# One-core convolution kernel: first pointwise convolution written out, work for TensorE in the last dense step, shared last depthwise tiles, portions, shorter chains

## What was changed

The last dense step issues 13 further matmuls whose results nobody reads (`idle`). The c1 loops are written out: 8 instead of 9 of the 36 tiles go to DVE, 24 instead of 21 tiles get their bias by a matmul (three of them before the input is quantised), and DVE folds ACT's tiles two at a time, after its own next tile. The first input portion is 2 of 3 cuts of a batch. In `rescale`, the scale comes by a shorter sequence. DVE moves two of the four last depthwise tiles from PSUM itself, and the others are folded by 1024 or 512 columns rather than read again with an accumulator. The first inputs of c2 and c3 are quantised in smaller portions, `last_scale` is computed behind the first of c3, and the very last output half is done as two quarters.

```diff
+            def idle(count):
+
+                for _ in range(count):
+                    nc.tensor.matmul(sums_ps[:, 0], keep.w_q[:, 0:NP], keep.minus_zero[:], start=True, stop=True,
+                                     skip_group_check=True)
...
+                    pe.wait_ge(keep.made, MADE)
+                    pe.wait_ge(st_done, p * 2 + (1 + GRANT))
+                    idle(5)
                     stage3(p, 1)
+                    idle(2)
+                    pe.wait_ge(st_done, p * 2 + (2 + GRANT))
+                    idle(5)
+                    pe.wait_ge(sum_done, p * 2 + 2)
+                    idle(1)
...
-            with act.Fori(0, NG // 2) as k:
-                for j in C1_ACT:
-                    act.wait_ge(c1_done, k * C1_TILES + (j + 1))
-                    if j in C1_OFFSET:
-                        nc.scalar.activation(c1_tile(by_two, k, j), c1_slot(ps, j), ACT.Relu).then_inc(c1_out, 1)
-                    else:
-                        nc.scalar.activation(c1_tile(by_two, k, j), c1_slot(ps, j), ACT.Relu,
-                                             bias=w1_bias[:, bass.ts(k * 2 + c1_group(j), 1)]).then_inc(c1_out, 1)
+            for n in C1_ACT:
+                act.wait_ge(c1_done, n + 1)
+                if n in C1_OFFSET:
+                    nc.scalar.activation(c1_tile(by_tile, n), c1_slot(ps, n), ACT.Relu).then_inc(c1_out, 1)
+                else:
+                    nc.scalar.activation(c1_tile(by_tile, n), c1_slot(ps, n), ACT.Relu,
+                                         bias=w1_bias[:, n // 6:n // 6 + 1]).then_inc(c1_out, 1)
...
+            for b in (0, 2):
+                act.wait_ge(c2_done, (NG - 1) * NB + (b + 1))
+                for h in range(2):
+                    at = slice(HALF * h, HALF * h + HALF)
+                    nc.scalar.activation(I[:, NG - 1, b, at], ps[:, 2 * b + h], ACT.Relu,
+                                         bias=keep.w2_bias[:, NG - 1:NG]).then_inc(c2_last, 1)
+                act.wait_ge(c2_last_dve, b // 2 + 1)
+                nc.scalar.activation(I[:, NG - 1, b + 1, 0:PX], I[:, NG - 1, b + 1, 0:PX], ACT.Relu).then_inc(c2_relu, 1)
+            act.wait_ge(c2_relu, 2)
...
-            link(nc.vector.memset(c1_most[:], 0.0))
             rescale(0, between=keep_w1_bias)
 
-            for b in range(NB - 1):
-                nc.vector.tensor_scalar(xq[:, b, :], fields[:, b], sc[:, 0, 3:4], IN_BF16,
+            for cuts in (slice(0, 2), slice(2, 6), slice(6, 9)):
+                nc.vector.tensor_scalar(x_cuts[:, cuts], f_cuts[:, cuts], sc[:, 0, 3:4], IN_BF16,
...
-            with dve.Fori(0, NG // 2) as k:
-                since = 0
-                for n, j in enumerate(C1_DVE):
-                    dve.wait_ge(c1_done, k * C1_TILES + (j + 1))
-                    nc.vector.tensor_scalar(c1_tile(by_two, k, j), c1_slot(ps, j), 0.0, 0.0, ALU.max, ALU.max,
-                                            accum_out=c1_peak[:, bass.ts(k * len(C1_DVE) + n, 1)])\
-                        .then_inc(c1_out_dve, 1)
-
-                    until = C1_ACT.index(j + 1) if n < len(C1_DVE) - 1 else len(C1_ACT)
-                    for i in range(since, until):
-                        dve.wait_ge(c1_out, k * len(C1_ACT) + (i + 1 + GRANT))
-                        dve.wait_ge(c1_folded, k * len(C1_ACT) + (max(i - 1, 0) + GRANT))
-                        most = c1_most[:, i % 2]
-                        nc.vector.tensor_tensor(out=most, in0=most, in1=c1_tile(by_two, k, C1_ACT[i]),
-                                                op=ALU.max).then_inc(c1_folded, 1)
-                    since = until
-            dve.wait_ge(c1_out_dve, NG // 2 * len(C1_DVE) + GRANT)
-            dve.wait_ge(c1_folded, NG // 2 * len(C1_ACT) + GRANT)
+            def fold_pair(i):
+
+                dve.wait_ge(c1_out, 2 * i + 2)
+                if i == 1:
+                    nc.vector.tensor_tensor(out=c1_most[:], in0=c1_pair(by_tile, 0), in1=c1_pair(by_tile, 1),
+                                            op=ALU.max).then_inc(c1_folded, 1)
+                else:
+                    dve.wait_ge(c1_folded, i - 1)
+                    nc.vector.tensor_tensor(out=c1_most[:], in0=c1_most[:], in1=c1_pair(by_tile, i),
+                                            op=ALU.max).then_inc(c1_folded, 1)
+
+            since = 1
+            for m, n in enumerate(C1_DVE):
+                until = sum(pair[1] < n - 2 for pair in C1_PAIRS)
+                for i in range(since, until):
+                    fold_pair(i)
+                since = max(since, until)
+                dve.wait_ge(c1_done, n + 1)
+                nc.vector.tensor_scalar(c1_tile(by_tile, n), c1_slot(ps, n), 0.0, 0.0, ALU.max, ALU.max,
+                                        accum_out=c1_peak[:, m:m + 1]).then_inc(c1_out_dve, 1)
+            for i in range(since, len(C1_PAIRS)):
+                fold_pair(i)
+            for n in range(2):
+                dve.wait_ge(c1_out, len(C1_ACT) - 1 + n)
+                dve.wait_ge(c1_folded, len(C1_PAIRS) - 1)
+                nc.vector.tensor_tensor(out=c1_most[:, n], in0=c1_most[:, n],
+                                        in1=by_tile[:, C1_ACT[n - 2]], op=ALU.max).then_inc(c1_folded, 1)
...
+            def quantise_halves():
+
+                two = 2 * FIELD
+                for at, ready in ((slice(0, two), q2_first), (slice(two, SLOT), q2_ready)):
+                    for b in range(2):
+                        nc.vector.tensor_scalar(q2[:, 0, b, at], I[:, 0, b, at], sc[:, 1, 3:4], ZERO,
+                                                ALU.mult, ALU.add).then_inc(ready, 1)
...
-                    nc.vector.tensor_scalar(I[:, g, b, 0:PX], I[:, g, b, 0:PX], 0.0, 0.0, ALU.max, ALU.max,
-                                            accum_out=c2_peak[:, b:b + 1]).then_inc(c2_peaks, 1)
-
-            quantise(0, 0)
+                    dve.wait_ge(c2_folded, g * NB + ((b - 1 if b < 2 else b) + GRANT))
+                    most = c2_most[:, b % 2 if b < 2 else 0]
+                    nc.vector.tensor_tensor(out=most, in0=most, in1=I[:, g, b, 0:PX],
+                                            op=ALU.max).then_inc(c2_folded, 1)
+                    if b == 1:
+                        dve.wait_ge(c2_folded, g * NB + (2 + GRANT))
+                        link(nc.vector.tensor_tensor(out=c2_most[:, 0], in0=c2_most[:, 0], in1=c2_most[:, 1],
+                                                     op=ALU.max))
+
+            def take_last(b):
+
+                dve.wait_ge(c2_done, (NG - 1) * NB + (b + 1))
+                nc.vector.tensor_scalar(I[:, NG - 1, b, 0:PX], ps[:, 2 * b:2 * b + 2].rearrange("p k n -> p (k n)"),
+                                        keep.w2_bias[:, NG - 1:NG], 0.0, ALU.add, ALU.max,
+                                        accum_out=c2_peak[:, b // 2:b // 2 + 1]).then_inc(c2_last_dve, 1)
+
+            def fold_first():
+
+                dve.wait_ge(c2_last, 2)
+                dve.wait_ge(c2_folded, (NG - 1) * NB + GRANT)
+                link(nc.vector.tensor_tensor(out=c2_most[:, 0], in0=c2_most[:, 0], in1=I[:, NG - 1, 0, 0:PX],
+                                             op=ALU.max))
+                link(nc.vector.tensor_tensor(out=c2_most[:, 1, 0:HALF], in0=c2_most[:, 0, 0:HALF],
+                                             in1=c2_most[:, 0, HALF:PX], op=ALU.max))
+
+            def fold_third():
+
+                most = c2_most[:, 1, 0:HALF]
+                for h in range(2):
+                    dve.wait_ge(c2_last, 3 + h)
+                    link(nc.vector.tensor_tensor(out=most, in0=most,
+                                                 in1=I[:, NG - 1, 2, HALF * h:HALF * h + HALF], op=ALU.max))
+                link(nc.vector.tensor_tensor(out=c2_most[:, 0, 0:HALF // 2], in0=most[:, 0:HALF // 2],
+                                             in1=most[:, HALF // 2:HALF], op=ALU.max))
+                link(nc.vector.tensor_reduce(c2_peak[:, 2:3], c2_most[:, 0, 0:HALF // 2], AX.X, ALU.max))
...
+                for mine in (slice(0, 2), slice(2, 5)) if b == 0 else (slice(0, 4),):
+                    nc.vector.tensor_scalar(Iq[:, mine, b, 0:PX], I[:, mine, b, 0:PX], sc[:, 2, 3:4], ZERO,
+                                            ALU.mult, ALU.add).then_inc(q3_ready, 1)
+                if b == 0:
+                    dve.wait_ge(scaled, 3)
+                    nc.vector.tensor_tensor(out=last_scale[:], in0=sc[:, 2, 2:3], in1=keep.w_scale[:, 2:3],
+                                            op=ALU.mult).then_inc(scale_read, 1)
+                    dve.wait_ge(scale_read, 1)
...
+            def offset(n):
+                for h in range(2):
+                    nc.tensor.matmul(c1_slot(ps, n)[:, h], w_q[:, NP * (n // 6):NP * (n // 6) + NP],
+                                     minus_zero[:, 0:CUT], start=True, stop=False, skip_group_check=True)
+
+            for n in C1_AHEAD:
+                offset(n)
```

(173 more changed lines are left out.)

60 lines of the change are left out of this document (25 added, 35 removed).

## The computation

```python
def _fake_quant(x, bits):
    qmax = 2.0 ** (bits - 1) - 1.0
    scale = jnp.maximum(jnp.max(jnp.abs(x)) / qmax, 1e-08)
    y = x / scale
    yq = jnp.clip(y + jax.lax.stop_gradient(jnp.round(y) - y), -qmax - 1.0, qmax)
    return yq * scale
...
x1 = relu(conv2d(x, w1, b1, 2, 2))                      # x: (16, 32, 32, 32)
x2 = relu(conv2d(concat((x, x1), 1), w2, b2, 2, 2))
x3 = relu(conv2d(concat((x, x1, x2), 1), w3, b3, 2, 2))
x4 = relu(conv2d(concat((x, x1, x2, x3), 1), w4, b4, 2, 2))
fea = relu(concat((x, x1, x2, x3, x4), 1))
fea = einsum('ij,bcjk,lk->bcil', H, fea, H)
x = conv2d(fea, w6, b6, 1, 1) + x
...
out = relu(_qconv(x, w1))                               # 1x1, 32 -> 192 planes
out = relu(_qconv(out, w2, padding=1, groups=PLANES))   # 3x3 depthwise
out = _qconv(out, w3)                                   # 1x1, 192 -> 32
return out + x
```

## Where the time went without the edit

| | |
|---|---|
| time, median of 3 runs | 394.29 us (392.97 to 395.1) |
| profiled execution: its own time | 394.38 us |
| profiled execution: its span | 392.6 us |
| mean granted TensorE clock | 0.986 |
| PE busy | 370.5 us (94%) |
| DVE busy | 289.0 us (74%) |
| ACT busy | 234.6 us (60%) |
| chain that ended last, by engine | PE 78%, DVE 11%, DMA 4%, issue 3%, ACT 2% |

### Profiler output for the unedited kernel

One profiled execution on the slowest core, in us unless ns is written; L12 is line 12 of the kernel. 1 busy time (PEld: TensorE's weight loads), 2 busy tenths in 40 slices (PEclk: granted clock), 3 DMA queues, 4 the chain that ended last, 5 costly groups with the idle time before them and its releaser, 6 DMA issues.

```text
span 392.6 us, 8020 instructions
## 1 busy us (share of the span) xinstructions
PE 370.5 (94%) x2870; PEld 270.8 (69%) x2873; DVE 289.0 (74%) x545; ACT 234.6 (60%) x377; POOL 13.5 (3%) x17
## 2 busy tenths in 40 slices
PE   8989999999999999899999999999984897999986
PEld 7867876878687788668786877887663342455532
DVE  5867678558937984696589379846986699677876
ACT  5446659537743955395367449544846696287761
POOL 6000000300030000000000000000000000000000
PEclk9999999999999999999999999999997699999999
DMA  8847254315333622453253334224100000000004
GB/s 242 237 100 189 66 119 142 93 45 131 100 80 89 173 61 53 100 144 93 48 120 104 79 86 113 60 55 112 55 2 2 1 0 0 3 2 2 4 27 187
DMA packets 19533, 32.56 MB, mean 83 GB/s; under 512 B 4528, under 2 KB 11568, under 8 KB 19504
## 3 DMA queue, kind: packets, MB, share of 16 engines
q1 hardware_dynamic: 18864, 31.14, 30.4%
q10 hardware_dynamic: 640, 1.03, 1.2%
HBM read 11.38 MB, written 2.10 MB: 34 GB/s over the span
## 4 chain that ended last, share of the span: by engine, by line
PE 78%; DVE 11%; DMA 4%; issue 3%; ACT 2%; DVEq 0%; ACTq 0%
PE sums_ps L768 28%; PE mix_ps L871 12%; PE ps L1307 7%; PE mix_ps L900 5%; PE mix_ps L827 5%; PE sums_ps L827 5%; PE mix_ps L875 4%; DMA D<-D 4%; PE ps L1347 3%; PE ps L1274 2%; DVE part L499 2%; PE mix_ps L909 1%; PE ps L1271 1%; PE mix_ps L811 1%; DVE q_I L1190 1%
## 5 line engine op out<-in xcount | busy, mean ns | idle before, releaser
L768 PE MATMUL sums_ps<-D,w_hl 128*128 128x512 f32 x504 | 122.9, 399 | 2.0 <-DMA D<-D 2.0
L768 PEld LDWEIGHTS sums_ps<-D,w_hl 128*128 128x128 f32 x504 | 93.5, 188 | 32.2 <-issue 6.3
L871 PE MATMUL mix_ps<-mix_hl,F_hl 128*128 128x288 f32 x360 | 64.4, 296 | 0.5 <-ACT Y L390 0.5
L390 ACT ACTIVATE Y<-mix_ps 128x288 f32<-128x288 f32 x120 | 48.9, 410 | 24.1 <-PE mix_ps L875 12.2
L871 PEld LDWEIGHTS mix_ps<-mix_hl,F_hl 128*128 128x128 f32 x360 | 55.4, 190 | 2.8 <-ACT Y L390 1.2
L328 ACT ACTIVATE r<-sums_ps,bias_sb 64x512 f32<-64x512 f32 x28 | 19.1, 682 | 48.2 <-PE sums_ps L768 48.1
L499 DVE TENSOR_TENSOR part<-mix_ps,part 64x512 f32<-64x512 f32 x16 | 11.1, 693 | 38.9 <-PE mix_ps L827 38.4
L1073 ACT ACTIVATE q_I<-ps,w_bias 128x1024 f32 x24 | 25.4, 1110 | 16.6 <-PE ps L1307 16.6
L875 PE MATMUL mix_ps<-mix_hl,X 96*128 96x288 f32 x120 | 35.3, 298 | 0.0
L1307 PE MATMUL ps<-q_q,diag 64*64 64x512 bf16 x576 | 33.3, 389 | 0.4 <-DVE q_q L1168 0.4
L348 ACT ACTIVATE D<-part 64x512 fp32r<-64x512 f32 x16 | 10.7, 670 | 32.6 <-DVE part L505 32.6
(11 more groups left out here) (133 smaller groups left out, 510.6 us busy)
## 6 DMA issues: line engine op xcount, KB each, us to landing
D<-D SPq DMA_DIRECT2D x88, 126.0 KB, 2.3
x_own<-in_x_pads SPq DMA_DIRECT2D x16, 288.0 KB, 3.7
F<-r SPq DMA_DIRECT2D x64, 64.0 KB, 2.0
F<-in_x_mix SPq DMA_DIRECT2D x16, 128.0 KB, 2.4
F<-part SPq DMA_DIRECT2D x32, 64.0 KB, 2.0
xb<-in_x_res SPq DMA_DIRECT2D x8, 256.0 KB, 2.7
out<-q_res SPq DMA_DIRECT2D x8, 256.0 KB, 2.0
w_raw<-in_w_conv SPq DMA_DIRECT2D x6, 192.0 KB, 4.4
```

What stands on the lines that cost most here:

```text
L390: nc.scalar.activation(Y[:, u, g], banks(p, u)[:, g % 4, 0:MIX], ACT.Copy).then_inc(y_out, 1)
L768: last = nc.tensor.matmul(conv_sums(s, u)[:, bank, :], w_hl[:, wp, n, d, :], D[f][u][:, xp, :, 4 * d:4 * d + RUN], start=start and d == 0 ...
L871: nc.tensor.matmul(y, F_hl[u][:, xp, h, k], mix_hl[:, wp], start=n == 0, stop=False, skip_group_check=True)
```

## On the chip

The kernel now needs 1.6% less time.

The changed kernel takes 388.08 us (median, 386.44 to 389.08) against 394.24 us: ratio 0.9842, 95% interval 0.9817 to 0.9867, so 6.2 us or 1.6% faster. The profiled execution took 389.08 us, its span is 387.3 us.

The account below looks back on a forecast made before the run. Bound by stage: Scalar in the first pointwise convolution, PE in the depthwise matmuls, half clock before the first tiles. Gains 2.5 + 0.4 + 0.6 + 1.0 + 0.3 + 0.8 + 0.3 = 5.9 us, less 0.6: 389.0 us, between 386.3 and 392.0.

Parts of the forecast that it names:

- The 0.6 us taken off for gaps: Whole kernel: 0.6 us subtracted from the summed gain of 5.9 us for gaps of the kind that queues add.
- With work for PE through the last step the clock stays at 1.00.: Before the first pointwise convolution: the granted clock, 0.50 from 300 to 310 us, would stay at 1.00.
- First tiles 1.5 us earlier: Start of the first pointwise convolution: with the clock held, tiles start about 1.5 us earlier and Scalar is fed at once.
- about 23 us busy: First pointwise convolution: Scalar, with 28 tiles for 27, stays about 23 us busy, waiting for PE under 1 us, not 3.6.
- Three folds of 554 ns behind the last tile shrink to one: End of the first pointwise convolution: Vector's folds behind the last tiles shrink from three of 554 ns to about one.
- Scale 0.2 and half portions 0.4 us: Between first and second convolution: a shorter sequence for the scale gives 0.2 us, the half portions 0.4 us.
- Depthwise matmuls unchanged: Depthwise convolution: its matmuls, bound by PE, don't change.
- Last depthwise tiles 1.0 us: Behind the depthwise matmuls: four accumulating reads, 4.57 us in all, shared between two engines, end 1.0 us earlier.
- Third scale and last_scale 0.3 us: Before the last convolution: the scale and the last_scale step of 0.17 us leaving the chain give 0.3 us.
- Last result 0.3 us: End of the kernel: the last result of 0.75 us is halved, giving 0.3 us.
- The first quantisation in two portions, 1.1 us less 0.3: Last convolution: first quantisation of 1.83 us cut to two groups of five gives 1.1 us; 0.3 returns waiting for batch two.
- The slower path: Thinner fillers let the clock fall to 0.50 at depthwise and last convolutions, PSUM slots held longer: 397 us; slower 0.03.

## Review

### Why the prediction was right, and where its steps missed

The prediction, 389.0 us in a range of 386.3 to 392.0 with 0.86 for faster, holds the measured 388.08 us. Its summed terms were 5.9 us; the traces show 6.33 us behind the start of the dense block's last DCT stage. The total came out close partly by luck, as errors cancel: the first pointwise convolution gave 1.1 us more than forecast, the first quantisation for the last convolution 0.6 us less. The 0.6 us taken off for gaps has no counterpart in the traces.

**The main cause of the measured outcome** is that the first pointwise convolution ends 4.0 us earlier: from the start of the last DCT stage to the closing folds (Vector's last instructions on the running maximum) it takes 32.31 us and not 36.29. Its two parts are worth most together. Four kernels with the new part behind this convolution show it. With neither the 13 filler matmuls nor the rewritten convolution the median was 391.59 us, with the fillers alone 391.91, with the rewrite alone 390.05, with both 388.08: 3.5 us together, of which the fillers alone give nothing and the rewrite alone 1.5. Together they kept the mean clock at 1.0 in every execution. With the clock at full in both traces, the rewrite saves 1.9 us (32.31 against 34.25), and with the old loops a held clock saves 2.0 us (34.25 against 36.29). Everything behind that convolution gives 2.35 us by the traces; a kernel with only that part of the change took 391.59 us, against 394.44 for the kernel before beside it.

**"With work for PE through the last step the clock stays at 1.00."** The outcome was right, the reason was incomplete: the fillers in the last step don't do it alone. The kernel before with only the 13 filler matmuls took 394.40 us, ratio 0.9997: no gain in the median, with a mean clock of 0.996 or lower in seven of ten executions (393.1 to 395.81 us); the three at 0.998 or 1.0 took 391.3 to 392.8 us. The changed kernel with the fillers but without the three pairs of bias matmuls ahead of the first tiles showed a lowered clock in five of six executions and took 388.88 us. Only with both was it 1.0 every time, in eight of eight (four of the changed kernel, four of one that differs from it only in the last convolution). The bias matmuls, which the prediction didn't count as work for the clock, run in the gap in which PE waits for the scale and the first quantised input. Without the fillers but with the bias pairs the clock fell at about 300 us in the trace, was lowered in all four executions, and the kernel took 390.05 us. PE "hardly works" fits only the first half of the stretch that the prediction names, 1.09 us busy of five; from 305 to 310 us it was busy 4.12 us of five, at half speed on the first tiles. The Trainium skill, page "TensorE: Matmul & The Clock Gate", Part 1, says that the activity window runs free of the kernel, so that the same program meets it at a different phase each time; the executions here fit that, though no run shows the phase itself: the kernel without the pairs ahead took 386.94 us at a mean clock of 1.0 and 392.07 at 0.991.

**First tiles 1.5 us earlier:** measured 1.67 us (0.58 to the start of quantising the first input, 1.09 from there to Scalar's first tile). This includes the removed memset, for which the prediction had 0.4 us more, so 1.9 us forecast stand against 1.67.

**The stage would stay at "about 23 us busy" for Scalar with less than 1 us of waiting.** The waiting was right (0.3 us), the size was not: 28 tiles took 21.25 us and not 23.19. The step took the busy sum of the lines, in which back-to-back instructions overlap; 22.6 us busy and 3.6 us of waiting had already been more than the 23.19 us that the stage lasted. The pitch is 0.70 and 0.79 us a tile, as before; what went is the waiting. This is the term that was too small: 2.5 + 0.4 us forecast, 4.0 measured. An earlier start of 1.5 us and two folds of 554 ns make 2.6 us by themselves, so the 2.5 us had nothing in them for a shorter Scalar stage, which gave 1.94 us, and too much for the folds, as the next step shows.

**Three folds of 554 ns behind the last tile shrink to one:** no. From the end of Scalar's last tile to the closing folds it is 1.24 us against 1.61, a gain of 0.37. Vector was on its last two pair folds (one fold of two tiles takes 958 ns) from 326.15 to 328.10 us by the chain, and Scalar's last tile ended at 328.09, so two single folds were still to come. A pair fold saves 0.15 us of Vector's time (2 x 554 against 958 ns) but comes in larger lumps. The Trainium skill, page "VectorE: DVE Perf Modes", section on the TRN2 errata, states a fixed term of about 150 cycles an instruction at 0.96 GHz, which makes 156 ns, an estimate from that page; the saving of 150 ns agrees with it.

**Scale 0.2 and half portions 0.4 us, before the depthwise convolution:** 0.12 (with the closing folds) and 0.40. **Depthwise matmuls unchanged:** 33.49 us in both. **Last depthwise tiles 1.0 us:** 0.82. **Third scale and last_scale 0.3 us:** 0.41. **Last result 0.3 us:** 0.44.

**The first quantisation in two portions, 1.1 us less 0.3:** this step failed. The stage gained 0.16 us. PE did start 0.75 us sooner after the quantising began (1.13 against 1.88 us), but the first half of the batch needs all six groups, so only 2 of its 12 matmuls could run on the first two groups; then PE stood still for 0.28 us, until the portion of three groups was ready 2.01 us after the start, later than the single portion of 1.83 us had been. With those 12 matmuls ordered by group, 4 can run first, the break disappears and the stage is 11.87 us and not 12.25. The split of the last piece also costs: its matmuls and the extra bias matmul take 2.89 us against 2.75.

**The slower path** forecast at 397 us, a clock falling in the depthwise convolution for want of filler work, didn't come: the granted clock was 1.00 in every stretch of the changed kernel's trace, and its mean was 1.0 in all four executions.

What stays open: in an execution without a trace the place of a clock fall isn't known, and one trace, of the changed kernel with the old convolution put back, shows a fall in the dense block as well, after PE had waited 1.48 us for a DMA. How much of the spread within one kernel comes from there, and why the eight executions with fillers and bias pairs show none there either, was not tried. The dense block spreads the times at full clock too: in the traces in which the clock held up to there, the last DCT stage began anywhere from 294.45 to 297.02 us, in code that all these kernels share, and the four executions of the changed kernel, all at 1.0, lie 2.6 us apart. What a clock fall of 10 us costs the rewritten convolution is open as well: no trace shows one, and the two executions without fillers at a mean of 0.986 took 391.3 and 391.6 us.

### What to carry to other kernels

Filler matmuls held the clock in every execution only where no thin stretch was left behind them: look at PE's busy time microsecond by microsecond up to the first real matmul, and at the granted clock of every execution rather than of one trace, which here showed a gain of 2 us that the median didn't have. Work that is useful anyway and needs no late input, such as a bias matmul here, makes a filler that costs nothing extra. When the first input of a stage is cut into portions, count how many instructions of the consumer can run on the first portion in its own order; here it was two of 12, and the gain came only when the order changed with the portions. A line's busy sum of back-to-back instructions overstates the stage (25.8 us busy in a stage of 21.25 us); take the pitch from the chain. When two traces are compared "with the clock falling", check that it is low for as long in both.

### What the runs showed of the hardware

A short fall of the clock on the first tiles isn't hidden, although Scalar and not PE bounds that stage at full clock: some 3.4 us at half speed cost 1.54 us with the old loops (35.79 against 34.25 us). Half speed over 3.4 us takes 1.7 us from PE, an estimate from that trace, so nearly all of it came through. With the new loops, and the bias pairs moved as well, a fall as long went with 2.18 us more (34.49 against 32.31). The clock may fall although PE has just become fully busy again (in the kernel without bias pairs ahead, busy 0.99 us of the microsecond in which the granted clock left 1.00, after two with 0.23 and 0.57). And waits of PE for a DMA that differ by 0.14 us (1.48 against 1.34) stood before the same 18 matmuls once at a lowered clock, 0.64 over three microseconds and 6.02 us for the 18, and once at full clock, 4.47 us.
